# Cross-attention with scores formed twice: rows for the maxima, columns for the exponentials

## The chip, the cores and the metric

The kernel is a whole two-layer decoder and runs on one core of one Trainium2 chip. The metric is device time in microseconds (us) of one execution; lower is better.

## What is computed

x holds 16 sequences of 100 rows of width 256, ctx 16 sequences of 361 context rows. Six stages follow each other, each with a residual add and a layer norm: self-attention, cross-attention 0, an expert layer (8 experts, top 2), a gated recurrence, cross-attention 1 (masked) and a second expert layer (16 experts, top 2). The change lies in the two cross-attentions:

```python
query, key, value = split(x @ wq + bq), split(ctx @ wk + bk), split(ctx @ wv + bv)   # 16 heads of 16
scores = jnp.einsum('bhqd,bhkd->bhqk', query, key) / 4
scores = jnp.where(mask == 0, -jnp.inf, scores)      # cross-attention 1 only
out = jnp.einsum('bhqk,bhkd->bhqd', softmax(scores), value) @ wo + bo
x = layernorm(x + out)
```

## The kernel before

All tensors are float32. Where float32 accuracy is wanted at a cheaper rate, a value is split into a high part rounded to fp32r and the remainder (also fp32r), and products are summed over the parts.

Each stage is a block of five hand-written instruction queues (TensorE, ScalarE, VectorE, GpSimd and SyncE, which issues the DMAs); engines wait for each other only through semaphores that count (`need(engine, semaphore, count)`). Between stages all engines meet at a barrier. Inside a stage `pipeline` runs `body` once a sequence with a few sequences of lead and of lag, so that in iteration i the engines work on the projections of a later sequence, the scores of sequence i, and the outputs of earlier ones. Within an iteration every queue walks through eight steps p = 0..7, in the order written; a step handles one pair of heads, and the other work is dealt out over the steps by hand.

In a cross-attention before the change, one sequence is:

- x is transposed (L768), q is projected in float32 to 4 tiles in which every column stands twice (L774), evacuated (L927), split (L886, L707), and multiplied by head masks on GpSimd into a high and a low tile per head (L712, eight instructions of 128x400).
- ctx arrives transposed by DMA, is split by GpSimd (L720, L722); keys are projected with six fp32r matmuls of 362 columns for each of two halves (L787); ScalarE writes the high parts (L872), VectorE the low ones (L970), into the two halves of the partitions of `kr`, so that one contraction of 128 covers high and low keys. Values are projected with 18 fp32r matmuls of 256 columns (L797).
- Scores: for each head two fp32r matmuls of 362 columns (L747, L748) give 100 rows x 361 keys; in cross-attention 1 a bf16 matmul adds the mask first (L746). VectorE takes the negated maxima of a pair (L977), ScalarE the exponentials with that maximum as bias (L881), TensorE transposes each head's probabilities in three pieces (L758, 48 a sequence), and VectorE and ScalarE copy the transposes to `pT` (L917, L855).
- The outputs are 48 float32 matmuls of 100 columns in four column tiles (L813), ScalarE's copy, a transpose back, a division by the sum (L939, L941), another transpose, the output projection (L829), the residual add, and the norm (L952 to L961, with GpSimd's power at L699). The row is stored by SyncE (L676).

One PSUM bank, `ps_p`, serves the x, q, key and value projections in turn, `ps_s` (four banks) the scores, `ps_t` (two banks) the transposes, `ps_o` (one) the outputs. SyncE issues three or four DMAs a sequence: x (L668), ctx (L670), the mask (L673), and the store.

Of the kernel before, what the change touches and what calls it, by code (L numbers as in the profile page):

```python
# [99 lines left out]
def pipeline(eng, n, ahead, behind, first, body, ring=2):  # L100
# [6 lines left out]
    with eng.Fori(0, turns) as t:  # L107
        for k in range(ring):
            i = first + k
            body(At(t * ring + i, t + i // ring, i % ring, n, ring))  # L110
# [468 lines left out]
def cross_attention(nc, dram, name, early, x_in, x_out, mask=None):  # L579

# [8 lines left out]
    NPAIR = HEADS // 2  # L589
    V_TILES = {6: (0, 1), 7: (2,)}  # L590
    ready = 7 if mask is not None else 4
    both = (0, 1)
    x, ctx = early.x, early.ctx
    ident, hm, wq, bq, wk, bk, wv, bv, wo, bo = early.t.values()
    cr = [[st.sb(f"cr_{n}{k}", [P, KC, KEYS_EVEN], F32R) for k in both] for n in ("hi", "lo")]
    wkr, wvr = ([st.sb(f"{w}_{n}", [P, KC, D], F32R) for n in ("hi", "lo")] for w in ("wkr", "wvr"))
    zero = st.sb("zero", [P, 1])
    PARTS = ((0, 0), (0, 1), (1, 0))
    xb = [st.sb(f"xb{k}", [ROWS, D]) for k in both]
    xT = st.sb("xT", [P, KC, ROWS])  # L600
# [31 lines left out]
    first_bank = {"x": ps_s[:, 0, :], "q": ps_s[:, 1, :], "k0": ps_s[:, 2, :], "k1": ps_s[:, 3, :], "v01": ps_t[:, 0, :], "v2": ps_t[:, 1, :]}  # L632

    def room(part, i):

        return first_bank[part] if isinstance(i, int) and i == -1 else ps_p[:, :]

    def turn(pe, sem, i):

        if not (isinstance(i, int) and i == -1):  # L640
            need(pe, sem, i + 2)

    s = {n: st.sem(n) for n in (
# [16 lines left out]
    with st.block() as block:  # L660
# [21 lines left out]
        def _(pool):  # L682
# [11 lines left out]
            def body(at):  # L694
# [28 lines left out]
                if isinstance(i, int) and i == -2:  # L723
                    for t in pr:
                        pool.memset(t[:, :, :], 0.0).then_inc(s["pr_zeros"], 1)
# [1411 lines left out]
```

## Time and profile before

| | |
|---|---|
| median of 3 runs | 1834.34 us (1829.51 to 1839.12) |
| profiled execution, span from first to last instruction | 1833.3 us |
| PE busy | 1496.5 us, 82% |
| DVE busy | 1049.2 us, 57% |
| POOL busy | 864.7 us, 47% |
| ACT busy | 804.2 us, 44% |
| cross-attention 0 | about 240 to 602 us |
| cross-attention 1 | about 1132 to 1526 us |

The profiled execution is one of its own; its time is known by its span, 1.0 us under the median of the runs. PE is TensorE's matmuls and transposes (PEld its weight loads), DVE VectorE, ACT ScalarE, POOL GpSimd, SPq the queue of SyncE. Starts of matmuls are measured and their ends modelled, so that the distance from one start to the next, and not the duration, tells what a matmul takes in a stream. A float32 matmul stands in the trace as two instructions, an fp32r one as one.

### The profile page before, as it was taken

Reading aid. Unit: us, or ns where it says so; the run is one execution under the profiler, and the core shown is the slowest. Engines: PE = TensorE matmul, PEld = TensorE weight load, DVE = VectorE, ACT = ScalarE, POOL = GpSimd, SP = SyncE. Lnnn points to the kernel's source line nnn. Section 1 sums busy time; section 2 is a strip of 40 time slices with the busy share of each in tenths; the row PEclk is TensorE's granted clock in tenths of the full one; section 3 lists DMA queues with packets and bytes.
Section 4 is the critical chain, followed back from the end, with each engine's and each line's share of the span. In section 5 each row is a group of like instructions: output and inputs, shape, how many; then the busy total and the mean of one; then the engine's idle time right before and its main releaser. Section 6 shows DMA issues by size and latency. Waiting matters only on the chain. (4 is left out here: it accounts for less than half of the span.)

```text
span 1833.3 us, 38957 instructions
## 1 busy us (share of the span) xinstructions
PE 1496.5 (82%) x12952; PEld 1321.0 (72%) x12953; DVE 1049.2 (57%) x2615; ACT 804.2 (44%) x1770; POOL 864.7 (47%) x789
## 2 busy tenths in 40 slices
PE   7999969999998308999999696999999995069940
PEld 6999859999997307878788585899999984036630
DVE  3666667777776303333334487677777772325546
ACT  2343437677765202222222495566666661124320
POOL 3444365566552175586650363655555521721236
PEclk9999989999999558999999898999999995559985
DMA  3111110110000525222200321111111106412223
GB/s 119 39 44 35 43 28 24 35 29 25 25 25 7 188 65 198 92 97 92 97 23 23 101 81 32 28 33 33 31 31 31 31 5 229 152 54 75 80 75 106
DMA packets 74124, 117.53 MB, mean 64 GB/s; under 512 B 12158, under 2 KB 67134, under 8 KB 72510
## 3 DMA queue, kind: packets, MB, share of 16 engines
q1 hardware_dynamic: 64994, 84.56, 14.8%
q0 software_dynamic: 9056, 32.02, 5.2%
q8 instruction: 41, 0.67, 0.2%
q14 instruction: 33, 0.27, 0.0%
HBM read 87.10 MB, written 29.43 MB: 64 GB/s over the span
## 5 line engine op out<-in xcount | busy, mean ns | idle before, releaser
L881 ACT ACTIVATE xa_pr<-xa_ps_s,xa_nmx 100x361 f32<-100x361 f32 x512 | 259.8, 559 | 131.0 <-DVE xa_nmx L977 129.5
L977 DVE TENSOR_REDUCE xa_nmx<-xa_ps_s 100x2 f32<-100x722 f32 x256 | 232.4, 908 | 73.9 <-PE xa_ps_s L748 71.8
L758 PE MATMUL xa_ps_t<-xa_w_ident,xa_pr 100*121 100x100 f32 x1536 | 213.2, 271 | 18.5 <-ACT xa_pT L855 15.5
L758 PEld LDWEIGHTS xa_ps_t<-xa_w_ident,xa_pr 100*121 100x121 f32 x1536 | 191.7, 185 | 33.0 <-ACT xa_pT L855 21.4
L747 PE MATMUL xa_ps_s<-xa_kr,xa_qm_hi 128*100 128x362 f32 x512 | 209.3, 409 | 3.7 <-DVE xa_kr L970 3.7
L748 PE MATMUL xa_ps_s<-xa_kr,xa_qm_lo 128*100 128x362 f32 x512 | 168.4, 329 | 0.0
L917 DVE COPY xa_pT<-xa_ps_t 121x300 f32<-121x300 f32 x256 | 119.0, 465 | 61.9 <-PE xa_ps_t L758 61.8
L699 POOL TENSOR_TENSOR xa_rstd<-xa_ve,xa_minus_half 100x1 f32<-100x1 f32 x32 | 17.6, 551 | 288.1 <-DVE xa_ve L957 288.1
L855 ACT ACTIVATE xa_pT<-xa_ps_t 121x300 f32<-121x300 f32 x256 | 107.4, 420 | 25.5 <-PE xa_ps_t L758 24.7
L1475 DVE TENSOR_TENSOR ff_h<-ff_ps_u,ff_rg 128x512 f32<-128x512 f32 x64 | 44.3, 692 | 123.9 <-PE ff_ps_u L1397 81.4
L1058 POOL TENSOR_TENSOR w_split<-w_raw,w_zero 128x6144 fp32r<-128x6144 f32 x7 | 73.0, 10428 | 85.7 <-DVEq L1491 85.7
L1181 POOL DMA_INDIRECT xs<-r_xa,r_slot x64 | 75.4, 1179 | 79.1 <-issue 79.1
L712 POOL TENSOR_TENSOR xa_qm_hi<-xa_qhi,xa_w_hm 128x400 fp32r<-128x400 f32 x128 | 109.6, 856 | 3.3 <-POOL xa_qlo L707 1.6
L712 POOL TENSOR_TENSOR xa_qm_lo<-xa_qlo,xa_w_hm 128x400 fp32r<-128x400 f32 x128 | 109.6, 856 | 0.0
L1427 PE MATMUL ff_ps_y<-w_split,ff_hT_hi 128*128 x256 | 98.4, 418 | 4.3 <-DVE ff_hT_lo L1479 2.5
L1452 ACT ACTIVATE ff_hT_hi<-ff_ps_h 128x512 fp32r<-128x512 f32 x64 | 38.3, 599 | 138.0 <-PE ff_ps_h L1406 138.0
L1060 POOL TENSOR_TENSOR w_split<-w_raw,w_split 128x6144 fp32r<-128x6144 f32 x7 | 94.3, 13468 | 0.5
L747 PEld LDWEIGHTS xa_ps_s<-xa_kr,xa_qm_hi 128*100 128x100 f32 x512 | 86.2, 168 | 9.2 <-POOL xa_qm_lo L712 3.9
L872 ACT ACTIVATE xa_kr<-xa_ps_p,xa_w_bk 64x362 fp32r<-64x362 f32 x120 | 67.0, 559 | 58.2 <-PE xa_ps_p L787 56.7
L1397 PE MATMUL ff_ps_g<-w_split,ff_xT_hi 128*128 x256 | 84.6, 412 | 5.1 <-POOL w_split L1060 3.8
L748 PEld LDWEIGHTS xa_ps_s<-xa_kr,xa_qm_lo 128*100 128x100 f32 x512 | 86.2, 168 | 0.2
L746 PE MATMUL xa_ps_s<-xa_mb,xa_maskid 100*100 100x362 bf16 x256 | 82.0, 320 | 5.0 <-DVE xa_mb L923 4.9
(295 smaller groups left out, 3970.3 us busy)
## 6 DMA issues: line engine op xcount, KB each, us to landing
w_raw<-in_ff_w POOLq DMA_DIRECT2D x6, 3072.0 KB, 10.6
xa_ctx<-in_ctxT SPq DMA_DIRECT2D x32, 361.0 KB, 3.7
ff_x<-xs SPq DMA_DIRECT2D x72, 128.0 KB, 2.0
ys<-ff_y SPq DMA_DIRECT2D x72, 128.0 KB, 1.7
w_w<-in_ff_w SPq DMA_DIRECT2D x2, 4096.0 KB
w_raw<-in_ff_w SPq DMA_DIRECT2D x2, 3072.0 KB, 20.7
xs<-sa_zeros SPq DMA_DIRECT2D x16, 320.0 KB, 3.4
w_gb<-in_ff_gb SPq DMA_DIRECT2D x1, 4096.0 KB
```

Of the source, the lines that this page charges most:

```text
L712: done = pool.tensor_tensor(qm[n][nxt][:, t, :, :], part[:, t, :].unsqueeze(1).to_broadcast([P, QH, ROWS]), hm[:, :].unsqueeze(2).to_broad ...
L746: pe.matmul(bank, maskid[0:ROWS, 0:ROWS], mb[par][:, :], start=True, stop=False)
L747: pe.matmul(bank, qm[0][par][:, h // QH, h % QH, :], kr[par][:, h // QH, :], start=mask is None, stop=False)
L748: done = pe.matmul(bank, qm[1][par][:, h // QH, h % QH, :], kr[par][:, h // QH, :], start=False, stop=True)
L758: done = pe.transpose(ps_t[0:KTW, g, k * ROWS:(k + 1) * ROWS], pr[p % 4][:, g, k * KTW:(k + 1) * KTW], ident[0:ROWS, 0:ROWS])
L855: act.activation(pT[par][:, 2 * p + 1, :, :], ps_t[0:KTW, 1, 0:3 * ROWS].rearrange("p (k n) -> p k n", k=3), ACT.Copy).then_inc(pt_sb[p][1 ...
L881: done = act.activation(pr[p % 4][:, g, 0:KEYS], ps_s[0:ROWS, 2 * (p % 2) + g, 0:KEYS], ACT.Exp, bias=nmx[par][:, h:h + 1])
L917: dve.tensor_copy(pT[par][:, 2 * p, :, :], ps_t[0:KTW, 0, 0:3 * ROWS].rearrange("p (k n) -> p k n", k=3)).then_inc(pt_sb[p][0], 1)
L977: dve.tensor_reduce(nmx[par][:, 2 * p:2 * p + 2], ps_s[0:ROWS, 2 * (p % 2):2 * (p % 2) + 2, 0:KEYS], AX.X, ALU.max, negate=True).then_inc( ...
L1060: pool.tensor_tensor(lo, raw, hi, ALU.subtract).then_inc(ready, 1)
L1397: done = pe.matmul(bank[:, :], xT[nx][par][:, c, :], gu[:, at, nw, m, c, k * HALF:(k + 1) * HALF], start=c == 0 and nx == nw, stop=c == KC ...
L1427: pe.matmul(ps_y[:, :].rearrange("p (n d) -> p n d", n=2), hT[0][:, q, :], down[:, at_post, :, q, :], start=q == 0, stop=False)
```

## The change

In both cross-attentions:

- q (scaled by 1/4 through its weights) is projected once, not doubled: 4 float32 matmuls. GpSimd splits it (two instructions of 128x200). Two DMAs write the parts to DRAM (`qd`) and four read them back into `qs`, in blocks of 16 partitions: rows 0 to 31 the high parts of a pair of heads, rows 32 to 63 the same again, rows 64 to 95 the low parts, with zeros where the other head of the pair stands.
- Keys: ScalarE evacuates each half (128x362), GpSimd splits it (two instructions), and 12 SBUF-to-SBUF DMAs a half (24 a sequence, 32 partitions x 362 each) pack the parts into `ks` in the order high, low, high for each pair of heads. Sixteen further partitions of `ks` hold ones.
- Row scores: one fp32r matmul of 362 columns a head over 96 partitions, used only for the maxima. In cross-attention 1 VectorE adds the mask while it takes the maximum, by one `tensor_tensor_reduce` a head.
- The negated maxima are split (GpSimd), transposed eight heads at a time (TensorE), copied (ScalarE) and spread into the sixteen partitions of `qs` that meet the ones (GpSimd, two instructions of 16x800), so that the second product subtracts them.
- Column scores: keys are stationary, and for each of twelve units (four pairs of pairs x three key tiles) two fp32r matmuls of 200 columns over 112 partitions give 121 keys x 400; in cross-attention 1 a bf16 matmul of 400 columns adds the mask first. ScalarE's exponential reads this and writes `pT` at once: no transposes of probabilities and no copies of them.
- ScalarE takes the high part of ctx; GpSimd the low part. Rows of sequence i+1 are formed in the iteration of the columns of sequence i, keys of sequence i+2 are projected, x of sequence i+3. SyncE's queue is written out without a loop; it now holds 33 DMAs a sequence, 35 in cross-attention 1.

```diff
+            def pack_k(m, at):
+                j, k = at.i + 2, at.slot(2, 2)
+                need(sp, k_lo[m], j + 1)
+                need(sp, s["st"], NU * (j - 2) + NU // 2 * (m + 1))
+                for r, n in enumerate(SOURCE[1]):
+                    for g in range(4):
+                        sp.dma_start(ks[k][32 * r:32 * r + 32, 4 * m + g, :].bitcast(F32), kp[n][m][k][32 * g:32 * g + 32, :].bitcast(F32)).then_inc(k_landed[m][k], 16)
...
+            def body(at):
+                i = at.i
+                if at.on(2):
+                    need(sp, s["q_lo"], i + 3)
+                    for n in both:
+                        sp.dma_start(qd_rows[i + 2, n], qp[n][at.slot(2, 2)][:, :, :].bitcast(F32)).then_inc(q_stored[at.slot(2, 2)], 16)
+                if at.on(-2):
+                    need(sp, s["xo"], i - 1)
+                    sp.dma_start(x_out[i - 2], xo[at.slot(-2, 2)][:, :]).then_inc(stored[at.slot(-2, 2)], 16)
+                if at.on(2):
+                    need(sp, q_stored[at.slot(2, 2)], whole(at, 2, 2, 2))
...
+                    need(sp, s["st"], NU * (i - 1))
+                    for b, n in enumerate(SOURCE[0]):
+                        for r in both:
+                            row = 32 * b + HD * r
+                            sp.dma_start(qs[at.slot(2)][row:row + HD, :, r, :].bitcast(F32), qd_pack[i + 2, n, r]).then_inc(q_landed[at.slot(2)], 16)
+                    pack_k(0, at)
...
+                if at.on(2):
+                    pack_k(1, at)
```

```diff
+            for t in qs:
+                pool.memset(t[0:PACK, :, :, :].bitcast(F32), 0.0).then_inc(s["qs_set"], 1)
+            for n, t in enumerate(ks):
+                pool.wait_ge(s["qs_set"], 4 + n)
+                pool.memset(t[PACK:PACK + ONES, :, :].bitcast(F32), 1.0).then_inc(s["qs_set"], 1)
...
+            def spread_max(h, j, k):
...
+                pool.tensor_tensor(qs[k][rows, 4 * h:4 * h + 4, :, :].rearrange("p g r n -> p (g r) n"), nzT[h][rows, :].unsqueeze(1).to_broadcast([ONES, 8, ROWS]),
+                                   pick[rows, :].unsqueeze(2).to_broadcast([ONES, 8, ROWS]), ALU.mult).then_inc(shift[h], 1)
...
+            def split_keys(m, at):
...
+                pool.tensor_tensor(kp[0][m][k][:, :], kf[m][:, :], zero[:, :].to_broadcast([P, KEYS_EVEN]), ALU.add).then_inc(k_hi[m], 1)
+                need(pool, k_hi[m], j + 1)
+                pool.tensor_tensor(kp[1][m][k][:, :], kf[m][:, :], kp[0][m][k][:, :], ALU.subtract).then_inc(k_lo[m], 1)
```

```diff
+            def row_scores(p, at):
...
+                need(pe, s["nmax"], GROUPS * j + p - 1)
+                for r in both:
+                    done = pe.matmul(ps_s[0:ROWS, 2 * (p % 2) + r, 0:KEYS_EVEN], qs[at.slot(1)][0:PACK, p, r, :], ks[k][0:PACK, p, :], start=True, stop=True)
...
+            def column_scores(u, at):
...
+                if u % 6 == 0:
+                    need(pe, shift[u // 6], i + 1)
...
+                need(pe, s["exp"], NU * i + u - 1)
+                bank = ps_t[0:kn, u % 2, 0:QUAD]
+                if mask is not None:
+                    pe.matmul(bank, maskid[0:kn, 0:kn], mbT[k][0:kn, c, :].unsqueeze(1).to_broadcast([kn, 4, ROWS]), start=True, stop=False)
                 for g in both:
...
+                    done = pe.matmul(ps_t[0:kn, u % 2, g * 2 * ROWS:(g + 1) * 2 * ROWS], ks[k][0:PACK + ONES, 2 * t + g, k0:k0 + kn],
+                                     qs[at.slot(0)][0:PACK + ONES, 2 * t + g, :, :], start=mask is None, stop=mask is None or g == 1)
...
+            def body(at):
+                for p in range(GROUPS):
+                    if at.on(1):
+                        row_scores(p, at)
+                    if at.on(0):
+                        for u in UNITS[p]:
+                            column_scores(u, at)
+                    if at.on(-1):
+                        outputs(p, at)
+                    project(p, at)
```

`UNITS` deals the twelve units over the steps as (0, 1), (2), (3, 4), (5), (6, 7), (8), (9, 10), (11). In `project`, steps 0 and 1 hold the key projections, 2 and 5 the transposes of the maxima, 3 and 4 the values, 6 the transposes of x and 7 the q projection; `outputs` has the output matmuls at step 2, and later pieces at 4, 6 and 7. All of `project` still shares the one bank `ps_p`. GpSimd's order in an iteration is: split of the second half of the maxima, split of q, split of key half 0, the power, split of key half 1, spread of the second half of the maxima, the residual bias, split and spread of the first half of the next sequence's maxima, low part of ctx.

## Rows read from the trace of the kernel before

**Rows 1.** Busy time by stretch: start:end, length, busy (instructions) by engine, clock, DMA.

```profile
core 0: us, PE busy (x) PEld busy (x) DVE busy (x) ACT busy (x) POOL busy (x), PEclk, DMA share, GB/s
322.12:490.24 168.12, 163.52 (x1875) 156.90 (x1874) 131.03 (x257) 117.44 (x257) 95.38 (x104) 1.00 0.10 28
1243.54:1428.84 185.30, 183.21 (x2003) 174.06 (x2001) 134.37 (x265) 117.35 (x256) 95.18 (x104) 1.00 0.11 31
```

**Rows 2.** Timeline of VectorE: normed rows of two sequences, seven others between them.

```profile
322.12 0.41 DVE L961 TENSOR_SCALAR xa_xo<-xa_y,xa_mv,xa_rstd 100x256 f32<-100x256 f32 x1
...
490.24 0.41 DVE L961 TENSOR_SCALAR xa_xo<-xa_y,xa_mv,xa_rstd 100x256 f32<-100x256 f32 x1
```

**Rows 3.** Timeline of TensorE in cross-attention 0: start, us, instruction.

```profile
343.23 0.32 PE L748 MATMUL xa_ps_s<-xa_kr,xa_qm_lo 128*100 128x362 f32 x1
343.39 0.32 PE L747 MATMUL xa_ps_s<-xa_kr,xa_qm_hi 128*100 128x362 f32 x1
...
344.72 0.78 PE L758 MATMUL xa_ps_t<-xa_w_ident,xa_pr 100*121 100x100 f32 x6
345.27 0.39 PE L747 MATMUL xa_ps_s<-xa_kr,xa_qm_hi 128*100 128x362 f32 x1
...
355.29 0.28 PE L797 MATMUL xa_ps_p<-xa_wvr_hi,xa_cr_lo 128*121 128x256 f32 x1
355.40 0.28 PE L797 MATMUL xa_ps_p<-xa_wvr_lo,xa_cr_hi 128*121 128x256 f32 x1
...
358.06 1.03 PE L829 MATMUL xa_ps_o<-xa_w_wo,xa_oT 128*100 128x256 f32 x4
358.92 0.78 PE L758 MATMUL xa_ps_t<-xa_w_ident,xa_pr 100*121 100x100 f32 x6
...
361.67 1.93 PE L774 MATMUL xa_ps_p<-xa_xT,xa_w_wq 128*128 128x100 f32 x16
```

**Rows 4.** Timeline of TensorE in cross-attention 1, with the mask's matmul.

```profile
1266.56 0.32 PE L746 MATMUL xa_ps_s<-xa_mb,xa_maskid 100*100 100x362 bf16 x1
...
1266.88 0.33 PE L748 MATMUL xa_ps_s<-xa_kr,xa_qm_lo 128*100 128x362 f32 x1
```

**Rows 5.** Groups of one iteration of cross-attention 0: busy, mean ns | idle before.

```profile
L881 ACT ACTIVATE xa_pr<-xa_ps_s,xa_nmx 100x361 f32<-100x361 f32 x17 | 8.7, 559 | 3.7 <-DVE xa_nmx L977 3.6
...
L977 DVE TENSOR_REDUCE xa_nmx<-xa_ps_s 100x2 f32<-100x722 f32 x8 | 7.2, 906 | 1.4 <-PE xa_ps_s L748 1.3
...
L970 DVE SCALAR_TENSOR_TENSOR xa_kr<-xa_ps_p,xa_w_bk,xa_kr 64x362 fp32r<-64x362 f32 x4 | 2.4, 595 | 0.1
...
L712 POOL TENSOR_TENSOR xa_qm_hi<-xa_qhi,xa_w_hm 128x400 fp32r<-128x400 f32 x4 | 3.4, 857 | 0.2 <-POOL xa_qlo L707 0.2
...
L722 POOL TENSOR_TENSOR xa_cr_lo<-xa_ctx,xa_cr_hi 128x724 fp32r<-128x724 f32 x1 | 1.8, 1750 | 0.1
```

**Rows 6.** Timeline of SyncE's queue: start, us to issue, DMA.

```profile
342.77 0.30 SPq L668 DMA_DIRECT2D xa_x<-x  x1
343.26 0.56 SPq L670 DMA_DIRECT2D xa_ctx<-in_ctxT  x1
...
1036.01 0.43 SPq L166 DMA_DIRECT2D xa_w_wq<-in_xa_wq  x1
1036.48 0.43 SPq L166 DMA_DIRECT2D xa_w_bq<-in_xa_bq  x1
```

**Rows 7.** The page's DMA issues: count, KB each, median us to landing.

```profile
xa_ctx<-in_ctxT SPq DMA_DIRECT2D x32, 361.0 KB, 3.7
...
ys<-ff_y SPq DMA_DIRECT2D x72, 128.0 KB, 1.7
```

**Rows 8.** Busy time of whole stages, and of the first one's start and end.

```profile
239.90:602.00 362.10, 335.53 (x3744) 318.46 (x3744) 271.78 (x520) 234.41 (x512) 194.01 (x216) 0.98 0.08 23
1131.00:1526.00 395.00, 374.38 (x4000) 352.83 (x4000) 277.46 (x536) 234.68 (x512) 194.11 (x219) 0.98 0.09 27
239.93:253.85 13.92, 9.54 (x48) 9.08 (x49) 11.98 (x14) 3.00 (x6) 9.41 (x14) 0.74 0.00 0
...
585.00:602.00 17.00, 8.75 (x128) 6.46 (x128) 5.66 (x18) 3.74 (x10) 1.10 (x2) 0.80 0.05 13
```

**Rows 9.** Timeline of GpSimd at the start of cross-attention 0.

```profile
243.74 2.91 POOL L725 MEMSET xa_pr<- 100x726 f32 x4
```

More of the change, by code:

```diff
@@ L106, in pipeline @@
         body(At(i, i // ring, i % ring, n, ring))
[L107 to L110, printed above, removed]
+    if turns:
+        with eng.Fori(0, turns) as t:
+            for k in range(ring):
+                i = first + k
+                body(At(t * ring + i, t + i // ring, i % ring, n, ring))
     for i in range(first + turns * ring, n + behind):
@@ L690, in _ @@
+            pool.tensor_scalar(bq[:, :], bq[:, :], HD ** -0.5, None, ALU.mult).then_inc(s["wq"], 1)
             if mask is not None:
-                pool.tensor_scalar(maskid[:, :], ident[:, :], MASKED, None, ALU.mult).then_inc(s["zeros"], 1)
-            pool.wait_ge(s["zeros"], ready)
-            def body(at):
-                i, half, par = at.i, at.turn, at.place
+                pool.tensor_scalar(maskid[:, :], ident[:, :], MASKED, None, ALU.mult).then_inc(s["set"], 1)
+            pool.wait_ge(s["set"], 5 if mask is not None else 4)
@@ new lines, in project, with outputs @@
+                if p == 7 and at.on(3):
+                    need(pe, s["xT_sb"], i + 4)
+                    if isinstance(i, int) and i == -3:
+                        pe.wait_ge(s["wq"], 2)
+                    for m in range(KC):
+                        for c in range(KC):
+                            done = pe.matmul(ps_p[:, m * ROWS:(m + 1) * ROWS], wq[:, c, m * P:(m + 1) * P], xT[:, c, :], start=c == 0, stop=c == KC - 1)
+                    done.then_inc(s["q_ps"], 1)
+            def outputs(p, at):
+                i, prv = at.i, at.slot(-1, 2)
+                if p == 2:
+                    need(pe, s["exp"], NU * i)
+                    need(pe, v_sb[1], i)
@@ new lines, in body @@
+            def body(at):
+                i = at.i
+                for p in range(GROUPS):
+                    if at.on(1):
+                        row_max(p, at)
+                    if at.on(-2):
+                        norm(p, at)
+                    if at.on(-1):
+                        outputs(p, at)
+                    if p in (3, 4) and at.on(1):
+                        values(p - 3, at)
+                    if mask is not None:
+                        masks(p, at)
+                    if p == 7 and at.on(3):
+                        need(dve, s["q_ps"], i + 4)
+                        need(dve, s["q_lo"], i + 3)
+                        dve.tensor_tensor(q[:, :, :], ps_p[:, 0:KC * ROWS].rearrange("p (c n) -> p c n", c=KC),
+                                          bq[:, :].unsqueeze(2).to_broadcast([P, KC, ROWS]), ALU.add).then_inc(s["q_sb"], 1)
@@ L2100, in layout @@
             t[f"{n}_b{c}"] = a[bn]
[L2101 to L2103 removed]
+        for c in "qk":
+            t[f"{n}_b{c}"] = columns(t[f"{n}_b{c}"])
         for c in "vo":
```

507 lines of the change are left out of this document (260 added, 247 removed).

## The prediction

> **What bounds the kernel now.** I read the busy time by stretch first. Eight iterations of cross-attention 0 take 168.12 us and eight of cross-attention 1 185.30 us [rows 1]; the stretches run from the norm of one sequence to that of the eighth after it [rows 2]. [...] TensorE sets both periods. The two stages are 362 and 395 us long [rows 8]; only they change. The reader should see that a sequence less on TensorE is worth 32 sequences' time, until another queue takes over.
>
> **TensorE, removed.** Starts in the timeline give prices in a stream. The fp32r matmul of 362 columns takes 343.39 - 343.23 = 0.16 us; six transposes take 345.27 - 344.72 = 0.55, 0.092 each; an fp32r matmul of 256 columns 0.11 to 0.12 [rows 3]. Gone in each sequence: 16 of the 32 score matmuls (2.6 us), 48 transposes (4.4), and half of the q projection's sixteen instructions, 1.93 us together [rows 3] (0.9). Sum 7.9 us. The row scores that stay have the same 362 columns; I give them the same price, since fewer contraction rows save no columns.
>
> **TensorE, added.** 24 fp32r matmuls of 200 columns. No fp32r matmul of under 256 columns is in the trace, so this is a price to bound. From below it is 0.093 us, the 256-column price scaled by columns. From above it is the rate of plain float32: four instructions, that is two matmuls of 256 columns, take 358.92 - 358.06 = 0.86 us, 0.43 a matmul [rows 3], so 0.34 for 200 columns. I take 0.11, because the nearest rows are those of the same type (362 and 256 columns both follow their columns). That is 2.6 us; the range keeps 2.2 and 8.1. Two transposes of maxima add 0.2. Cross-attention 0: 20.4 - 7.9 + 2.8 = 15.3 us. Cross-attention 1 also exchanges 16 mask matmuls (mask and high score start 0.32 us before the low one, so the mask is 0.16 [rows 4]; 2.5 us) for 12 of 400 columns, which I price at 0.18 plus 0.05 for the change of type, 2.8: 22.9 - 7.9 + 2.8 + 0.3 = 18.1 us.
>
> [...]
>
> **ScalarE.** An exponential of 361 columns is 0.56 us [rows 5]; of 400 at most 0.62, and twelve are 7.4 instead of 16 x 0.56 = 8.9. The eight copies of transposes and the four half-height key copies go; two full key evacuations (1.1), the high part of ctx (128x724, about 0.9), the copies of outputs and x (1.2 as before) and two tiny ones (0.5) remain or come. About 11 us: hidden.
>
> **VectorE.** In cross-attention 0 it keeps eight maxima of 0.91 (7.2) and loses its transposes' copies and the key parts (four of 0.6 [rows 5]): about 11 us. In cross-attention 1 sixteen masked maxima take the place of the eight. The form is not in the trace; half of a plain maximum, 0.45, bounds it below, the two-input instruction from PSUM of 362 columns, 0.6 [rows 5], above. With 0.55, small drains and two mask conversions: 14 to 15 us, under 18.1.
>
> **GpSimd.** It loses eight mask products of 0.86 and the high part of ctx. It gains four key splits, which scaled by columns from 1.75 us for 724 [rows 5] are 0.9 each (3.7), q's split (1.2), four tiny ones (1.5) and two spreads of 800 columns, each twice the 0.86 us of 400 columns less a fixed part, 1.6 (3.2). With the low part of ctx, the power and the residual bias it is about 12.6 us. Total hidden, but its order is not: between ScalarE's evacuation of the first keys and the subtraction's rows for unit 6 stand splits, power, split and spread, 1.8 + 0.55 + 1.8 + 1.6 = 5.8 us. TensorE reaches unit 6 some 9 us into the iteration and the evacuation ends near 2.7: just in time, no slack.
>
> **SyncE's queue.** This is where the change speaks against itself. Now it issues three DMAs a period. Issue prices: 0.43 us for a 128-partition load, next start 0.47 later; 0.30 for 100 rows; 0.56 for ctx [rows 6]. The pack of 32 partitions is not shown; bounds 0.30 and, with gaps, 0.61; I take 0.42, between the two plain loads. 24 packs 10.1, two q stores at 0.6 and four q reads at 0.48 make 3.1, x, ctx and the result 1.4: 14.6. Then the queue stands until the q stores have landed: a store of 128 KB lands 1.7 us after its issue [rows 7], of which the result's issue hides little; 1.5. Together 16.1 us, and 17.1 in cross-attention 1 with two mask loads. Behind that wait stand the q reads and half 0 of the packs; for them waits TensorE's first row score of the next iteration but they have half a period to spare. Half 1 is issued after the last column unit, 5 us, plus about 2 to land, and is wanted at step 4 of the next iteration, about 9 us later: hidden, with 2 us to spare. So the queue is within 1 us of TensorE's period and does not yet set it.
>
> [...]
>
> **Waits left on TensorE.** One PSUM bank serves the projections in turn. Projection 1 waits for the evacuation of projection 0, which ScalarE does after two exponentials (0.4 us); the transpose of maxima at step 5 waits for VectorE's value add (0.4); the q projection for a copy behind two exponentials (0.5). I add 1.3 us; bounds 0 and 3. Periods: 15.3 + 1.3 = 16.6 us (SyncE's 16.1 fits below it), and 18.1 + 1.1 = 19.2 us, since the mask matmuls cover 0.2 of the waits.
>
> **Start and end.** Before, the first scores come 13.9 us into the stage and the end takes 17 [rows 8]. After, GpSimd sets four tiles of 1600 columns and two of 2896 before anything else; at the 1 ns a column of the present clearing (2.91 us for 4 x 726) [rows 9] 12 us. Then q, its split, its trip through DRAM, the packs of sequence 0, its row scores beside the packs of sequence 1: about 46 us until iteration 0. Fourteen full periods, iterations 14 and 15 together 23 (no keys, then no rows), 12 for the last outputs. Cross-attention 0: 46 + 14 x 16.6 + 23 + 12 = 313 instead of 362, gain 49. Cross-attention 1: 47 + 14 x 19.2 + 27 + 12 = 355 instead of 394, gain 39. The profiled execution has a span of 1833.3 us; 1833.3 - 88 = 1745. The median is 1.0 over that span: 1746.
>
> **Rivals.**
>
> 1. *Narrow fp32r matmuls at the float32 rate.* The column unit then costs 24 x (0.34 - 0.11) = 5.5 us more a sequence, in about 30 periods. Periods 22 and 24.6, and with the longer start the kernel is slower: 1746 + 30 x 4.5 (1 us falls into the waits) = 1881. It decides from 0.23 us a matmul on. For it: one float32 price is in the trace, and no fp32r one under 256 columns. Against: 362 and 256 columns are in proportion. Chance 0.12.
> 2. *SyncE's queue sets the period.* If a pack costs 0.47 and q reads 0.6, its sum is 18 and 19; with 0.5 us more to land 18.5 and 20: 1746 + 14 x (1.9 + 0.8) = 1784. At the upper bound of 0.61 it is 20.7 and 21.7: 1746 + 14 x (4.1 + 2.5) = 1838, no change. Waiting rather than TensorE's work would show. Chance 0.22, most of it at 1765 to 1810; 0.05 for no gain.
> 3. *No waits on TensorE and cheap packs.* 15.3 and 18.1 us: 1746 - 14 x 2.4 = 1712. Chance 0.08.
> 4. *The forecast*, 1700 to 1785 with its own bounds (waits 0 to 3 us): chance 0.55. The remaining 0.03 is a start much longer than 46 us.
>
> **The numbers.** A measurement here tells 0.5%, 9 us. Faster takes in the forecast, rival 3 and most of rival 2: 0.81. Same 0.06, slower 0.13 (rival 1 and the worst of rival 2). The low end, 1685, is rival 3 with column matmuls at 0.093 and masks at no extra; the high end, 1815, takes in most of rival 2. Outside lie rival 1 and little else.
>
> **What would show it.** Periods near 16.6 and 19.2 us between norms; starts of column matmuls about 0.11 us apart (0.34 for rival 1); on SyncE, packs 0.42 apart and an empty stretch before half 0 (rival 2: none, and TensorE idle for a DMA into `ks` at steps 0 and 4); TensorE idle a microsecond or two a period for ScalarE and VectorE; iteration 0 about 46 us into the stage. The prediction is wrong if a landing takes much over 2 us, if GpSimd's spreads cost twice what I gave them, so that unit 6 waits, or if TensorE's clock falls in the gaps (it was granted 0.74 in the present start, where TensorE was busy 9.5 of 13.9 us [rows 8]).

## The result: slower by 9.4%

The changed kernel takes 2005.34 us in the median of 4 runs (2002.71 to 2013.82); the kernel before takes 1832.13 us beside it (4 runs, 1829.51 to 1839.12). The ratio is 1.0944, with a 95% interval of 1.0922 to 1.0966. Forecast were 1746 us and a range up to 1815.

The busy time by stretch comes first, with the columns of [rows 1]: eight periods of cross-attention 0, eight of cross-attention 1, and the two whole stages that answer to [rows 8].

```profile
376.37:566.53 190.16, 141.58 (x1506) 130.75 (x1505) 87.25 (x162) 69.16 (x161) 90.73 (x121) 0.86 0.38 94
1352.44:1589.82 237.38, 152.91 (x1603) 140.93 (x1602) 94.34 (x433) 70.50 (x160) 91.06 (x121) 0.81 0.33 85
241.43:669.70 428.27, 296.77 (x3008) 267.39 (x3008) 181.84 (x328) 139.30 (x320) 194.50 (x252) 0.80 0.33 81
1200.70:1703.00 502.30, 315.38 (x3200) 286.26 (x3200) 195.77 (x872) 141.70 (x320) 195.68 (x253) 0.79 0.31 79
```

A period, an eighth of each stretch, is 23.8 us instead of 21.0, and 29.7 instead of 23.2. TensorE did lose work: it is busy 17.7 us of a period instead of 20.4, and 19.1 instead of 22.9, at a lower clock (granted 0.86 and 0.81 instead of 1.00). But now it stands for a quarter of the time in cross-attention 0 and over a third in cross-attention 1, and no other engine is near full. The stages grew by 66 and 107 us, which is the whole loss (168 us between the spans, 2001.3 and 1833.3). When no engine is full, the next place to look is the queues. One period of SyncE's queue in cross-attention 0 (start, us from the first issue to the end of the last, DMA, count):

```profile
445.18 0.59 SPq L682 DMA_DIRECT2D qd<-xa_q_hi  x1
445.81 0.47 SPq L682 DMA_DIRECT2D qd<-xa_q_lo  x1
448.70 0.32 SPq L685 DMA_DIRECT2D x<-xa_xo  x1
449.36 2.70 SPq L694 DMA_DIRECT2D xa_qs<-qd  x6
452.16 2.42 SPq L675 DMA_DIRECT2D xa_ks<-xa_k_hi  x4
454.62 2.50 SPq L675 DMA_DIRECT2D xa_ks<-xa_k_lo  x4
457.16 2.49 SPq L675 DMA_DIRECT2D xa_ks<-xa_k_hi  x4
459.75 0.46 SPq L699 DMA_DIRECT2D xa_x<-x  x1
460.25 0.60 SPq L701 DMA_DIRECT2D xa_ctx<-in_ctxT  x1
460.95 2.45 SPq L675 DMA_DIRECT2D xa_ks<-xa_k_hi  x4
463.44 2.49 SPq L675 DMA_DIRECT2D xa_ks<-xa_k_lo  x4
465.98 3.47 SPq L675 DMA_DIRECT2D xa_ks<-xa_k_hi  x4
...
472.27 0.32 SPq L685 DMA_DIRECT2D x<-xa_xo  x1
```

Four packs take 2.5 us from the first's start to the next group's: 0.63 us a pack, 15.2 us for 24. The queue stands only between 446.28 and 448.70, and 1 us inside the last group: in five of the eight periods of the stretch one pack holds it 0.7 to 1.1 us longer than the others do, for a reason that no run shows. The reads of q are six (three blocks of two heads), not four as the texts ahead of the prediction say, so a sequence has 35 DMAs, and 37 in cross-attention 1. TensorE's timeline of the same period:

```profile
448.90 0.57 PE L828 MATMUL xa_ps_t<-xa_qs,xa_ks 112*121 112x200 f32 x4
449.31 0.60 PE L908 MATMUL xa_ps_o<-xa_w_ident,xa_oT 128*100 128x128 f32 x4
...
461.13 0.92 PE L811 MATMUL xa_ps_s<-xa_ks,xa_qs 96*100 96x362 f32 x2 [5.28 <-DMA xa_ks<-xa_k_hi]
...
462.97 0.51 PE L849 MATMUL xa_ps_p<-xa_cr_lo,xa_wkr_hi 128*128 128x362 f32 x1
463.27 0.51 PE L849 MATMUL xa_ps_p<-xa_cr_hi,xa_wkr_lo 128*128 128x362 f32 x1
...
466.74 0.33 PE L849 MATMUL xa_ps_p<-xa_cr_hi,xa_wkr_lo 128*128 128x362 f32 x1
466.91 0.49 PE L811 MATMUL xa_ps_s<-xa_ks,xa_qs 96*100 96x362 f32 x2
```

And the norm at the end of VectorE's period:

```profile
471.40 0.84 DVE L1062 TENSOR_SCALAR xa_xo<-xa_y,xa_mv,xa_rstd 100x256 f32<-100x256 f32 x1
```

Followed through, these rows close a loop. The result's store goes out at 448.70. Behind it, in order, stand the reads of q and the first twelve packs, issued by 459.65. TensorE's first row score of the next iteration waits for them until 461.13, after 5.28 us of nothing. From there it is 10.3 us to the norm (471.40), and 0.9 to the next store (472.27): 23.6 us, one period. Beside it: four column matmuls of 200 columns start 0.41 us before the next work, 0.103 us each. And after its idle time TensorE starts matmuls of 362 columns 0.30 us apart; by 466.91 they are 0.17 apart. The granted clock of the two stretches (PEclk) says the same, 0.50 and 1.00:

```profile
459.60:466.40 6.80, 5.27 (x19) 5.23 (x20) 2.49 (x6) 1.98 (x4) 0.96 (x2) 0.50 0.51 131
466.40:483.50 17.10, 12.49 (x170) 11.18 (x169) 8.43 (x14) 6.67 (x16) 10.40 (x14) 1.00 0.33 76
```

In cross-attention 1 the same loop has a longer branch. SyncE's queue there:

```profile
1382.29 0.32 SPq L685 DMA_DIRECT2D x<-xa_xo  x1
...
1394.84 0.53 SPq L704 DMA_DIRECT2D xa_mk<-in_mask  x1
...
1404.31 0.39 SPq L682 DMA_DIRECT2D qd<-xa_q_lo  x1
1412.02 0.33 SPq L685 DMA_DIRECT2D x<-xa_xo  x1
```

The conversion of the mask and the norm, on VectorE:

```profile
1398.92 0.35 DVE L1069 TENSOR_SCALAR xa_mb<-xa_mk 100x361 f32<-100x361 int32 x1 [12.93 <-DMA xa_mk<-in_mask]
...
1411.24 0.75 DVE L1062 TENSOR_SCALAR xa_xo<-xa_y,xa_mv,xa_rstd 100x256 f32<-100x256 f32 x1
```

The mask's load stands behind the store, six reads, twelve packs, x and ctx: 12.6 us. Its conversion starts 4.1 us later; VectorE has stood for it 12.93 us, and with VectorE the masked maxima and TensorE, which waits for them in turn. From the conversion to the store it is 13.1 us: 29.7 in all. Here the queue itself has 7 us to spare (1404.70 to 1412.02). The view of waits sums this over the program (us in total, times, longest):

```profile
DVE xa_mb L1069 <- DMA xa_mk<-in_mask: 200.6, 16, 20.8
PE xa_ps_s L811 <- DVE xa_nmx L1016: 144.6, 15, 11.8
PE xa_ps_s L811 <- DMA xa_ks<-xa_k_hi: 60.3, 12, 7.3
```

The groups of the page that answer to [rows 5], and the DMAs that answer to [rows 7]:

```profile
L1016 DVE CUSTOM_DVE_ANT_0 xa_junk<-xa_ps_s,xa_mb 100x361 bf16<-100x361 f32 x256 | 125.8, 531 | 72.8 <-issue 72.6
...
L750 POOL TENSOR_TENSOR xa_qs<-xa_nzT,xa_w_pick 16x800 fp32r<-16x800 f32 x64 | 97.4, 1522 | 121.1 <-ACT xa_nzT L941 95.4
...
xa_ks<-xa_k_hi SPq DMA_DIRECT2D x512, 45.2 KB, 1.9
```

A masked maximum took 531 ns in the mean of 256, a spread 1522 ns in the mean of 64, and a pack of 45.2 KB landed 1.9 us after its issue in the median of 512.

So there are three candidates, and the experiments are to weigh them: the loop through the mask, the loop through the result's store, and the queue's own sum of issues.

### The profile page after: what moved, and what is told of

Same layout as the page of the kernel before. It is cut to its first block and busy times, and to the rows that moved or that the text cites. A ratio compares the mean times of both kernels' runs of the same rounds, so it can differ in the third digit from the quotient of the medians.

```text
span 2001.3 us, 36948 instructions
## 1 busy us (share of the span) xinstructions
PE 1392.8 (70%) x11416; PEld 1200.3 (60%) x11417; DVE 877.7 (44%) x2759; ACT 615.4 (31%) x1386; POOL 867.9 (43%) x859
## 5 line engine op out<-in xcount | busy, mean ns | idle before, releaser
L811 PE MATMUL xa_ps_s<-xa_ks,xa_qs 96*100 96x362 f32 x512 | 154.2, 388 | 250.0 <-DVE xa_nmx L1016 144.6
L956 ACT ACTIVATE xa_pT<-xa_ps_t 121x400 f32<-121x400 f32 (+1 forms) x384 | 181.7, 503 | 423.7 <-PE xa_ps_t L828 420.3
L811 PEld LDWEIGHTS xa_ps_s<-xa_ks,xa_qs 96*100 96x100 f32 x512 | 84.4, 194 | 256.6 <-issue 170.3
L1008 DVE TENSOR_REDUCE xa_nmx<-xa_ps_s 100x2 f32<-100x722 f32 x128 | 114.5, 907 | 183.4 <-PE xa_ps_s L811 182.8
L828 PE MATMUL xa_ps_t<-xa_qs,xa_ks 112*121 112x200 f32 (+1 forms) x768 | 172.7, 336 | 4.9 <-ACT xa_pT L956 2.9
L1016 DVE CUSTOM_DVE_ANT_0 xa_junk<-xa_ps_s,xa_mb 100x361 bf16<-100x361 f32 x256 | 125.8, 531 | 72.8 <-issue 72.6
L828 PEld LDWEIGHTS xa_ps_t<-xa_qs,xa_ks 112*121 112x121 f32 (+1 forms) x768 | 147.3, 214 | 16.1 <-ACT xa_pT L956 8.6
L750 POOL TENSOR_TENSOR xa_qs<-xa_nzT,xa_w_pick 16x800 fp32r<-16x800 f32 x64 | 97.4, 1522 | 121.1 <-ACT xa_nzT L941 95.4
L1501 PE MATMUL ff_ps_u<-w_split,ff_xT_hi 128*128 x256 | 82.2, 403 | 0.0
L902 PE MATMUL xa_ps_o<-xa_pT,xa_va 121*32 121x100 f32 (+1 forms) x3072 | 76.0, 256 | 1.2 <-DVE xa_y L1044 1.2
## 6 DMA issues: line engine op xcount, KB each, us to landing
xa_ks<-xa_k_hi SPq DMA_DIRECT2D x512, 45.2 KB, 1.9
xa_ks<-xa_k_lo SPq DMA_DIRECT2D x256, 45.2 KB, 1.9
```

The source lines that it names most:

```text
L750: pool.tensor_tensor(qs[k][rows, 4 * h:4 * h + 4, :, :].rearrange("p g r n -> p (g r) n"), nzT[h][rows, :].unsqueeze(1).to_broadcast([ONES ...
L811: done = pe.matmul(ps_s[0:ROWS, 2 * (p % 2) + r, 0:KEYS_EVEN], qs[at.slot(1)][0:PACK, p, r, :], ks[k][0:PACK, p, :], start=True, stop=True)
L828: done = pe.matmul(ps_t[0:kn, u % 2, g * 2 * ROWS:(g + 1) * 2 * ROWS], ks[k][0:PACK + ONES, 2 * t + g, k0:k0 + kn], qs[at.slot(0)][0:PACK ...
L902: done = pe.matmul(ps_o[g * VW:(g + 1) * VW, j * ROWS:(j + 1) * ROWS], va[prv][0:kn, k, h, :], pT[prv][0:kn, h, k, :], start=k == 0, stop= ...
L956: act.activation(pT[at.slot(0, 2)][0:kn, 4 * t:4 * t + 4, c, :], ps_t[0:kn, u % 2, 0:QUAD].rearrange("p (h n) -> p h n", h=4), ACT.Exp).th ...
L1008: dve.tensor_reduce(nmx[k][:, 2 * p:2 * p + 2], ps_s[0:ROWS, 2 * (p % 2):2 * (p % 2) + 2, 0:KEYS], AX.X, ALU.max, negate=True).then_inc(s[ ...
```

## The experiments

Periods are mean distances between result stores or between norms, in us, over some ten of them; xa0 and xa1 are the two cross-attentions. The times of the changed kernel, e5 and e6 are medians of four runs, all others single runs; the four of the changed kernel lie 11 us apart, so differences of a few us between single runs say nothing.

| run | what differs from the changed kernel | us | xa0 | xa1 |
|---|---|---|---|---|
| changed kernel | | 2005.3 | 23.8 | 29.8 |
| e1 | mask loads lead the queue's body | 1945.0 | 23.8 | 25.4 |
| e2 | result's store behind x, ctx and mask, ahead of the second twelve packs | 1956.5 | 23.7 | 25.9 |
| e3 | packs of half the bytes | 1999.7 | 23.8 | 29.6 |
| e4 | keys through DRAM: 10 DMAs for 24; mask first; store between reads | 1810.3 | 18.8 | 20.8 |
| e5 | e4 with a better order | 1721.6 | 16.0 | 18.1 |
| e6 | e5, ones of `ks` set by VectorE | 1718.6 | as e5 | as e5 |
| e7 | e1, half the packs issued by ScalarE | 1910.8 | 23.6 | 24.2 |
| e8 | keys through DRAM, old order | 1915.9 | 23.4 | 25.4 |
| e9 | 24 packs, order of e5 | 1938.6 | 23.3 | 25.3 |
| e10 | e5, result's store ahead of q's reads again | 1798.4 | 19.6 | 20.5 |
| e11 | e5, mask loads at the end again | 1774.4 | 15.9 | 21.6 |
| e12 | order of e9, half the packs issued by ScalarE | 1806.0 | 18.8 | 20.7 |

The kernel before took 1830.0 beside e1 to e4, 1832.7 beside e5 to e8, 1832.6 beside e9 to e11 and 1832.0 beside e12.

**e1: the mask ahead of the packs.**

```diff
             def body(at):
                 i = at.i
+                if at.on(2) and mask is not None:
+                    need(sp, s["mb"], i + 1)
+                    sp.dma_start(mk[at.slot(2, 2)][:, :], mask[0][i + 2]).then_inc(m_landed[at.slot(2, 2)], 16)
...
                 if at.on(2):
                     need(sp, s["q_lo"], i + 3)
```

> The two mask loads stand first in SyncE's part of an iteration, ahead of the q stores, the store of the result and the packs. Theory 1 (VectorE, in order, stands at the mask of the sequence after next, which is loaded behind 12 packs, and SyncE in turn stands at the result's store, which VectorE makes later: a closed loop of about 29 us): cross-attention 1 goes from 29.7 us a period to SyncE's own issue time, 24 to 25 us, as cross-attention 0 now; the whole kernel 65 to 80 us less, about 1930. Rival (SyncE's issue time alone sets both periods): no change in period, within 10 us of 2001.

60 us come back, 14 x 4.4, all in cross-attention 1. The mask loop is real, and opening it leaves both stages near 24 to 25. I had expected 65 to 80 us.

**e2: the result's store later**, behind the loads of x, ctx and the mask and ahead of the second twelve packs.

```diff
-                if at.on(-2):
-                    need(sp, s["xo"], i - 1)
-                    sp.dma_start(x_out[i - 2], xo[at.slot(-2, 2)][:, :]).then_inc(stored[at.slot(-2, 2)], 16)
...
+                if at.on(-2):
+                    need(sp, s["xo"], i - 1)
+                    sp.dma_start(x_out[i - 2], xo[at.slot(-2, 2)][:, :]).then_inc(stored[at.slot(-2, 2)], 16)
                 if at.on(2):
                     pack_k(1, at)
```

> The store of the result stands behind the x, ctx and mask loads and ahead of the second twelve packs. Theory 1: the same loop is opened at its other end; cross-attention 1 falls to 24 to 26 us a period, and cross-attention 0 from 23.7 by at most 1 us, since the q reads still wait for the q stores to land: 1920 to 1940. Rival (issue time alone): 10 us less at most.

Cross-attention 1 gains nearly what e1 gained, since the mask loop runs through the store too. Cross-attention 0 does not move, though its store loop is open: something of equal height stands behind it. The kernel is 16 us over what I expected at most.

**e3: half the bytes a pack.** Left out: `ks` gets only keys 0 to 181 of each row; the others keep the ones that GpSimd's setting, here of all 112 partitions, gave them.

```diff
-                        sp.dma_start(ks[k][32 * r:32 * r + 32, 4 * m + g, :].bitcast(F32), kp[n][m][k][32 * g:32 * g + 32, :].bitcast(F32)).then_inc(k_landed[m][k], 16)
+                        sp.dma_start(ks[k][32 * r:32 * r + 32, 4 * m + g, 0:182].bitcast(F32), kp[n][m][k][32 * g:32 * g + 32, 0:182].bitcast(F32)).then_inc(k_landed[m][k], 16)
```

> Each of the 24 packs of a sequence copies 182 of the 362 columns; the other columns of the packed keys are left at one, so the later keys' scores are left out. Theory 2 (an issue costs SyncE 0.63 us whatever it carries): packs still start 0.63 us apart and the period of cross-attention 0 stays within 0.5 us of 23.7. Rival (the bytes or the DMA engines push back on the queue): packs 0.3 to 0.45 us apart, period 18 to 20 us, the kernel 100 us less.

SyncE's queue in this run:

```profile
406.17 2.42 SPq L677 DMA_DIRECT2D xa_ks<-xa_k_hi  x4
408.64 2.49 SPq L677 DMA_DIRECT2D xa_ks<-xa_k_lo  x4
```

The price is the same to the hundredth: a pack costs the queue 0.63 us at 45 KB and at half of that, and the bytes moved don't set the period.

**e4: keys through DRAM.** GpSimd's parts go out in two stores a half and come back in three reads that lay out four pairs of heads at once: 10 DMAs for 24. The mask leads, and the result's store stands between the reads of the halves.

```diff
+                for n in both:
+                    sp.dma_start(kd[j, n, m * P:(m + 1) * P], kp[n][m][k][:, :].bitcast(F32)).then_inc(k_stored[m][k], 16)
...
+                for r, n in enumerate(SOURCE[1]):
+                    sp.dma_start(ks[k][32 * r:32 * r + 32, 4 * m:4 * m + 4, :].bitcast(F32),
+                                 kd[j, n, m * P:(m + 1) * P].rearrange("(g d) n -> d g n", g=4)).then_inc(k_landed[m][k], 16)
```

> Keys go through DRAM as q does: two stores and three reads a half, 10 DMAs a sequence in place of 24 packs, with the same bytes packed; the mask loads first, the result's store late. Theory 2 (number of issues): SyncE's sum falls from about 22 to about 13 us with its waits, TensorE sets the period again: 16.5 to 18 us in cross-attention 0 and 19 to 20.5 in cross-attention 1; the kernel 1750 to 1790, under the kernel before. Rival (bytes and landings count, DRAM adds two more trips): periods of 20 us and more, 1830 or over.

Below the kernel before, but 20 us over the expectation. The queue stood ahead of the reads of half 1, with the next q stores behind it; hence e5.

**e5: the order put right,** from e4.

```diff
-                if at.on(2):
+                    store_k(0, at)
                     need(sp, q_stored[at.slot(2, 2)], whole(at, 2, 2, 2))
...
-                    store_k(0, at)
+                    store_k(1, at)
+                    read_k(0, at)
+                if at.on(-2):
+                    need(sp, s["xo"], i - 1)
+                    sp.dma_start(x_out[i - 2], xo[at.slot(-2, 2)][:, :]).then_inc(stored[at.slot(-2, 2)], 16)
...
                 if at.on(2):
-                    read_k(0, at)
-                    store_k(1, at)
-                if at.on(-2):
-                    need(sp, s["xo"], i - 1)
-                    sp.dma_start(x_out[i - 2], xo[at.slot(-2, 2)][:, :]).then_inc(stored[at.slot(-2, 2)], 16)
-                if at.on(2):
                     read_k(1, at)
```

> As the fourth run (keys through DRAM, masks first), with SyncE's order rewritten so that no issue stands behind a landing it needs not: q stores, stores of key half 0, q reads, stores of half 1, reads of half 0, result, x, ctx, reads of half 1. If SyncE's waits still cost the fourth run 18.9 us a period, it comes to 16.5 to 17.5 in cross-attention 0 and 19 in cross-attention 1: 1750 to 1775. If the rest is TensorE's own chain of waits, it stays at 1800 to 1815.

1721.56 us (4 runs, 1716.55 to 1724.63), ratio 0.94, interval 0.9375 to 0.9426: 28 us under the low end of what I expected. The window of ten periods in cross-attention 0:

```profile
380.00:540.00 160.00, 149.74 (x1917) 134.32 (x1916) 104.00 (x198) 84.46 (x198) 99.69 (x133) 1.00 0.62 154
```

Some of SyncE's issues in it:

```profile
410.59 0.43 SPq L674 DMA_DIRECT2D kd<-xa_k_lo  x1
411.12 1.38 SPq L681 DMA_DIRECT2D xa_ks<-kd  x3
```

The first row score of an iteration and the norm that follows it:

```profile
400.84 0.55 PE L819 MATMUL xa_ps_s<-xa_ks,xa_qs 96*100 96x362 f32 x2
...
409.10 0.84 DVE L1070 TENSOR_SCALAR xa_xo<-xa_y,xa_mv,xa_rstd 100x256 f32<-100x256 f32 x1
```

TensorE is busy 15.0 of 16.0 us at the full clock: it sets the period. From the first row score to the norm it is 8.3 us, where the changed kernel took 10.3. The DMA engines are busier than in the changed kernel (0.62 against 0.38) and the program is 284 us shorter.

**e6: the ones set by VectorE.**

```diff
-            for n, t in enumerate(ks):
-                pool.wait_ge(s["qs_set"], 4 + n)
-                pool.memset(t[PACK:PACK + ONES, :, :].bitcast(F32), 1.0).then_inc(s["qs_set"], 1)
...
+            for t in ks:
+                dve.memset(t[PACK:PACK + ONES, :, :].bitcast(F32), 1.0).then_inc(s["ks_set"], 1)
```

> As e5_dram_order, and VectorE, idle then, writes the ones of the packed keys, so that GpSimd reaches the scaling of q's weights 5 us earlier in each of the two stages. If that clearing lies on the path to iteration 0: 9 to 10 us less than e5_dram_order; if not: the same.

1718.6 us (1718.21 to 1722.11), ratio 0.9385, interval 0.9364 to 0.9406. This overlaps e5: GpSimd's setting of the ones is not on the path to a measurable degree. e5 and e6 are the fastest versions found.

**e7: half 1 of the packs on ScalarE's queue,** with the mask first, the result's store in its old place.

```diff
+                    if p < 4 and at.on(1):
+                        need(act, k_lo[1], i + 2)
+                        need(act, s["st"], NU * i)
+                        for r, n in enumerate(SOURCE[1]):
+                            act.dma_start(ks[at.slot(1, 2)][32 * r:32 * r + 32, 4 + p, :].bitcast(F32), kp[n][1][at.slot(1, 2)][32 * p:32 * p + 32, :].bitcast(F32)).then_inc(k_landed[1][at.slot(1, 2)], 16)
```

> Masks first; the twelve SBUF packs of key half 1 are issued by ScalarE's queue, three in each of steps 0 to 3 of the next iteration; half 0 stays on SyncE. Bytes, packets and number of DMAs are those of the changed kernel. Theory 2 (the issuing queue's time is the bound, not the DMA engines): SyncE's sum falls by 7.6 us, both periods to 17 to 20 us, the kernel to 1800 to 1850. Rival (DMA engines bound): both periods stay at 23.7 and 25, 1945. In between, 20 to 22 us a period, if the 7.6 us that ScalarE now issues hold up its exponentials.

The queue in cross-attention 0:

```profile
444.71 0.47 SPq L687 DMA_DIRECT2D qd<-xa_q_lo  x1
454.53 0.33 SPq L690 DMA_DIRECT2D x<-xa_xo  x1
```

I had expected 17 to 20 us a period and 1800 to 1850. The period of cross-attention 0 hardly moved, although SyncE has 7.6 us less to issue: it stands 9.35 us in front of the result's store instead of 2.4. The way round the loop is what it was, some 12.5 us from the store to the next row score, 10.2 to the norm and 0.9 to the store. So the loop holds this period by itself. Alone this didn't tell the loop from a cost of the copies themselves.

**e8: ten DMAs, old order.** From e4, the result's store goes back between the stores and the reads of q, and the mask loads behind ctx.

```diff
+                if at.on(-2):
+                    need(sp, s["xo"], i - 1)
+                    sp.dma_start(x_out[i - 2], xo[at.slot(-2, 2)][:, :]).then_inc(stored[at.slot(-2, 2)], 16)
...
-                if at.on(-2):
-                    need(sp, s["xo"], i - 1)
-                    sp.dma_start(x_out[i - 2], xo[at.slot(-2, 2)][:, :]).then_inc(stored[at.slot(-2, 2)], 16)
```

> Keys through DRAM (10 DMAs in place of 24) and nothing else: the mask loads stay behind the q reads and half 0's stores, the result's store ahead of the q reads. Cross-attention 0 as in the fourth run, 18 to 19 us a period. Cross-attention 1: the loop of theory 1 is still closed but has about 8 us less issue time in it: 22 to 25 us; the kernel 1850 to 1880. Without that loop it would be as the fourth run, 1810.

I had expected 18 to 19 us in cross-attention 0, and 1850 to 1880 in all; it is 23.4, and 1915.9. The queue:

```profile
473.05 0.47 SPq L689 DMA_DIRECT2D qd<-xa_q_lo  x1
481.22 0.33 SPq L692 DMA_DIRECT2D x<-xa_xo  x1
481.64 2.69 SPq L701 DMA_DIRECT2D xa_qs<-qd  x6
...
488.19 1.46 SPq L681 DMA_DIRECT2D xa_ks<-kd  x3
```

SyncE stands 7.7 us for the norm. With the sum of issues short, the store loop holds the period by itself at the old height, here with a store's landing and a DRAM read's in place of twelve packs.

**e9: the good order, 24 packs,** from e5.

```diff
-                    store_k(0, at)
...
-                    store_k(1, at)
-                    read_k(0, at)
+                    pack_k(0, at)
...
-                    read_k(1, at)
+                    pack_k(1, at)
```

> SyncE's order of e5_dram_order (masks first, result, x and ctx late), but with the 24 SBUF packs. Theory: two bounds of nearly the same height lie over each other, the sum of SyncE's issues (24 packs at 0.63 us, 6 q reads at 0.46 and the rest: 22 to 23 us) and the loop through the result's store. The order alone takes the loop away and leaves the sum: 23 to 24 us a period in cross-attention 0 and 24 to 25 in cross-attention 1, 1930 to 1950. If the order alone is the cause, the periods fall to 16 to 18 and the kernel to 1730 to 1800.

23.3 and 25.3, as expected, and the queue hardly ever rests:

```profile
469.79 0.47 SPq L687 DMA_DIRECT2D qd<-xa_q_lo  x1
472.51 2.70 SPq L695 DMA_DIRECT2D xa_qs<-qd  x6
...
483.92 0.51 SPq L699 DMA_DIRECT2D x<-xa_xo  x1
```

**e10 and e11: from e5, one order put back each.** In e10 the result's store stands ahead of the reads of q; in e11 the mask loads stand between ctx and the reads of half 1. The one of e10:

```diff
+                if at.on(-2):
+                    need(sp, s["xo"], i - 1)
+                    sp.dma_start(x_out[i - 2], xo[at.slot(-2, 2)][:, :]).then_inc(stored[at.slot(-2, 2)], 16)
+                if at.on(2):
                     need(sp, q_stored[at.slot(2, 2)], whole(at, 2, 2, 2))
...
                     read_k(0, at)
-                if at.on(-2):
-                    need(sp, s["xo"], i - 1)
-                    sp.dma_start(x_out[i - 2], xo[at.slot(-2, 2)][:, :]).then_inc(stored[at.slot(-2, 2)], 16)
```

> e5_dram_order with one edit: the result's store stands again ahead of the q reads. Theory (loop: the store waits for a norm that VectorE reaches at step 3, behind it stand q reads and key reads without which the next iteration can't start): periods rise from 16.0 and 18.1 to 21 to 24 us, the kernel to 1860 to 1900. Rival (a store's place costs no more than its issue): within 10 us of 1720.

> e5_dram_order with one edit: the two mask loads stand again behind the reads of half 0. Theory: cross-attention 0 unchanged at 16.0; in cross-attention 1 VectorE stands at step 5 for a load issued some 13 us into the iteration, 2 to 6 us a period over 18.1, the kernel 30 to 90 us over 1720. Rival (the load comes in time once packs are few): no change.

e10 costs 77 us, in both stages (14 x (3.6 + 2.4) = 84); I had expected 140 to 180, taking e8's period, but e8 also had the reads of half 0 later in the queue. e11 costs 53 us, all in cross-attention 1 (14 x 3.5 = 49). So either loop costs even where the queue is short.

**e12: all 24 copies as they are, two queues, good order,** from e7.

```diff
-                if at.on(-2):
-                    need(sp, s["xo"], i - 1)
-                    sp.dma_start(x_out[i - 2], xo[at.slot(-2, 2)][:, :]).then_inc(stored[at.slot(-2, 2)], 16)
...
                     pack_k(0, at)
+                if at.on(-2):
+                    need(sp, s["xo"], i - 1)
+                    sp.dma_start(x_out[i - 2], xo[at.slot(-2, 2)][:, :]).then_inc(stored[at.slot(-2, 2)], 16)
```

> All 24 copies of 45 KB stay SBUF to SBUF copies of the same bytes, but twelve are issued by SyncE and twelve by ScalarE, the mask loads lead, and the result's store stands behind the reads of q and the first twelve copies. So both bounds found so far (one queue's sum of issues, the loop through the result's store) are open at once and the copies themselves are unchanged. If the price is only the issuing queue's time: SyncE's sum is 12 x 0.62 + 6 x 0.47 + 1.1 + 1.4 = 12.8 us plus a landing of 2.4, about 15; ScalarE's own work of some 11 us plus twelve issues of 0.64 is 18.5 to 19. Then ScalarE sets periods of 18 to 20 us in cross-attention 0 and 19 to 21.5 in cross-attention 1, time 1780 to 1860. If the copies cost by themselves (the DMA engines busy with 4 KB rows of 32 partitions, or long landings): periods stay at 23 and 24 us or above as in the run with half the copies on ScalarE alone, time about 1910.

1806.0 us. The window of cross-attention 0, and ScalarE's queue in it:

```profile
400.00:560.00 160.00, 138.70 (x1629) 123.74 (x1628) 94.12 (x171) 73.04 (x171) 93.12 (x125) 0.97 0.46 113
```

```profile
408.62 0.61 ACTq L950 DMA_DIRECT2D xa_ks<-xa_k_lo  x1
409.26 0.62 ACTq L950 DMA_DIRECT2D xa_ks<-xa_k_hi  x1
```

Against e9 only the issue of twelve packs differs, by ScalarE, three in each of steps 0 to 3: 4.5 us a period and 132 us of the program. The copies and their bytes are the same, and those that ScalarE issues land later (2.3 to 2.4 us in the median against 1.9), so the gain is not theirs. (A row of a pack is 1.4 KB, 362 float32, not the 4 KB of the expectation.) The price of the packs is the issuing queue's time. What sets 18.8 us now is not settled: TensorE works 16.3 us of it, ScalarE 8.6 plus 7.6 of issuing, SyncE some 13.

## Why the prediction was wrong

**TensorE's terms held.** The forecast had 15.3 and 18.1 us of work, and 1.3 and 1.1 of waits. e5 runs the same TensorE instructions at a granted 1.00 and 0.99: 15.0 us busy of 16.0, and 17.1 of 18.1 (130.05 us in 138.00 from 1262 on), so the sum for cross-attention 1 was 1.0 too high. The column matmul is 0.103 us where I took 0.11, so rival 1 is out. A row score over 96 partitions is 0.16 us, as taken: in e5 two start 0.32 us before the next work (402.69 to 403.01). No run shows the 0.05 us for the change of type: in e5 a unit of one mask matmul and two column matmuls starts 0.37 us after the one before (1295.05 to 1295.42), where the forecast has 0.45; over twelve units that is nearly all of the 1.0.

**The other engines' prices held.** The masked maximum is 531 ns (0.55 taken), the spread 1522 (1.6). None limits: in e5 TensorE waits for the spreads 3.9 us in the whole program.

**The step that failed first: SyncE's sum of issues.** I took 0.42 us for a pack, "between the two plain loads"; it is 0.63, above even the 0.61 that I had put as its upper bound. That is 24 x 0.21 = 5.0 us. The miscount of q's reads is two more, 1.0, and the landing of the q stores is waited for 2.25 us in e9 (470.26 to 472.51), not 1.5. The forecast's 16.1 us are 22.9 in truth, over TensorE's 16.6; the packs that hold the queue 1 us longer add some 0.6 a period. Rival 2 named this mechanism, but its price ended where the bound did: at 0.61 it gave 1838, "no change". e9 with both loops open shows the queue nearly by itself: 23.3 and 25.3 us, 1938.6. The forecast's bounds came from DMAs between DRAM and 100 to 128 partitions; no row showed a copy within SBUF, and its price lay outside theirs. In e3 a pack costs 0.63 us at 45 KB and at half of it, so this price is not one of bytes.

**The step that failed second: what stands behind the waits.** I wrote that the reads of q and half 0 stand behind the landing of the q stores, and that they have "half a period to spare". I asked what the queue waits for and what waits for the queue, but not whether these are the same chain. They are: store of the result, reads and packs, row score, norm, store of the result. The landing was costed and the store ahead of it only as work that "hides little". Its wait for the norm is the wait that matters: 9.35 us in e7, 7.7 in e8. With the queue's sum short, the same loop is 23.6 us in e7; e8's is 23.4, with landings in place of packs, and e10's, with the reads of half 0 earlier, 19.6. In the changed kernel the loop and the queue's sum are equally high, and so e2, e7 and e8, which each remove one, gain next to nothing in cross-attention 0. e5 and e12 remove both or relieve both, and gain.

**The mask load was taken as 1.0 us of issue.** It is that, and a third loop too: e1 gives back 60 us for moving two DMAs, with no work removed; e11 takes 53 for putting them back. No rival had it, because I asked of each engine how busy it is, and VectorE at 15 of 18 us (it is 11.8) seemed to have slack; but its work was done in the order written, and its conversion stood ahead of the maxima.

**The start.** I put 46 us to the first iteration. It is 54.8 in cross-attention 0 (296.2 - 241.4, the first column matmul), and 61.5 in cross-attention 1 (1262.2 - 1200.7) against 47. GpSimd's settings were as costed (6.09 + 5.07 us against 12). The packs are what the start has too much: with keys through DRAM (e5) it is 46.8 and 48.2 us. The mask's place is the rest in cross-attention 1: e1 starts there after 56.3. What follows iteration 13 takes 41.7 and 38.9 us, against 35 and 39.

**The clock.** The forecast named a falling clock as what would make it wrong, without a price. It was granted 0.86 and 0.81 in the periods, and 1.00 in e5. The same work keeps TensorE busy 17.7 us a period instead of 15.0. It falls to 0.50 within the 5.28 us of nothing (0.85 in their mean) and stays there from 459.60 to 466.40; in the window of e5, which has no such gap, it is 1.00 throughout. So it goes with the waits, and it lengthens the loop in its turn: the stretch from the first row score to the norm takes 10.3 us here and 8.3 in e5. That puts the clock's share of the 23.6 us at about 2, an estimate from these two stretches; no run tried it apart.

The sum closes: fourteen iterations take 331.8 us where the forecast had 232, and 401.9 where it had 269 (the first ones of cross-attention 1 are shorter than 29.7); the starts are 9 and 14 us longer, the end of cross-attention 0 7. 1746 + 99 + 133 + 23 + 7 = 2008, measured 2005. From there back: the mask loop 60 us (e1), the rest of order 6 (e9, too little for single runs to tell), the second queue 132 (e12); or in place of that the fewer DMAs, 217 (e9 to e5). The shares hold for this sequence of steps alone: where two bounds are equally high, the one removed last shows the gain. e5, 1721.6 us, does what the forecast said of the change and 24 us more, its periods being 0.6 and 1.1 us shorter: the new arithmetic gains, and the way its operands travel loses more.

## What to carry to other kernels

Before small DMAs are added, give the issuing queue a line of its own in the sum, with a price measured for that kind of copy; where there is none, let the range go well past the dearest row. Then follow each wait in an in-order queue all the way round: if what the queue waits for is made from what it issues behind that wait, the period is the length of the loop, however little each engine is busy. Where two bounds are equally high, removing one shows nothing; an experiment has to open both before one of them is acquitted.

## What was not expected of the hardware

A copy within SBUF of 32 partitions holds its issuing queue 0.63 us on SyncE and 0.64 on ScalarE (e12), and on SyncE the same with half of the 45 KB (e3); a DRAM store or read of 181 KB holds it mostly 0.43 to 0.47 (e5; single ones up to 1.6 us, single packs up to 1.8 in the changed kernel), the reads although they too write 32 partitions. So a trip through DRAM in ten DMAs costs the queue about 4.5 us where 24 direct copies cost 15.2, and the longer landing (3.9 us in the median for these reads, 1.9 for a pack) is all but hidden by order: TensorE waits 16.4 us for these reads in the whole of e5.

The issue is not small beside the transfer either: 0.63 us a pack, and 1.9 us to its landing. On SyncE this time was the bound. Moving half of the packs to ScalarE's queue took 132 us off (e9 to e12), although those packs land 2.3 to 2.4 us after their issue.
